# Lane numbers, a unit matrix and zeros in a PSUM bank, in a graph network's edge loops on Trainium2

**Profiler page.** The page is one execution under the profiler, slowest core; times in us unless marked ns, Lnnn a source line. Parts: engine busy times, 40 slices in busy tenths (PEclk is TensorE's granted clock), DMA queues, the critical chain, the costliest instruction groups (busy, mean ns, idle before and its releaser), DMA issues. The chain is left out here.

```text
span 9059.0 us, 172600 instructions
## 1 busy us (share of the span) xinstructions
PE 6437.7 (71%) x29604; PEld 5123.3 (57%) x29605; DVE 5894.2 (65%) x18020; ACT 2567.4 (28%) x6875; POOL 6592.5 (73%) x6759
## 2 busy tenths in 40 slices
PE   6555555555688888888788888888745666666657
PEld 4443333333455555555588888887635555555555
DVE  4444444444566666666688888888845666666667
ACT  3111111111011111111355555555433333333322
POOL 6777777777777777777677777777667777777752
PEclk7556666666555555555555555555556777777778
DMA  5222222222222222222355555555435665666653
GB/s 196 60 64 64 64 64 64 65 64 62 52 61 62 62 62 62 62 62 62 96 136 137 136 136 136 136 137 136 121 78 129 152 150 144 155 150 149 149 135 78
DMA packets 1031683, 926.16 MB, mean 102 GB/s; under 512 B 210913, under 2 KB 911477, under 8 KB 1031495
## 3 DMA queue, kind: packets, MB, share of 16 engines
q0 software_dynamic: 214496, 443.25, 17.7%
q1 hardware_dynamic: 627671, 341.67, 14.8%
q10 hardware_dynamic: 189400, 139.98, 7.5%
HBM read 734.34 MB, written 192.49 MB: 102 GB/s over the span
## 5 line engine op out<-in xcount | busy, mean ns | idle before, releaser
L597 PE MATMUL stage_ps_agg<-stage_hot,stage_msg 128*128 128x128 f32 x6656 | 1562.7, 409 | 1349.4 <-DMA stage_msg<-xt,stage_index 1004.4
L597 PEld LDWEIGHTS stage_ps_agg<-stage_hot,stage_msg 128*128 128x128 f32 x6656 | 1355.4, 302 | 1632.4 <-issue 624.3
L1613 POOL DMA_INDIRECT slots<-big,stage_index x1664 | 1656.3, 995 | 512.5 <-issue 449.9
L586 POOL DMA_INDIRECT stage_msg<-xt,stage_index x1664 | 1624.6, 976 | 530.0 <-issue 472.3
L1157 POOL DMA_INDIRECT big<-q,stage_index x1664 | 1594.4, 958 | 546.9 <-issue 490.2
L586 POOL DMA_INDIRECT stage_msg<-xt_next,stage_index x1664 | 1601.9, 963 | 531.1 <-issue 513.7
L621 DVE TENSOR_TENSOR big<-big,stage_ps_agg 128x128 f32 x3328 | 952.6, 286 | 1432.0 <-PE stage_ps_agg L597 1072.2
L575 ACT ACTIVATE stage_index<-big 128x4 int32 (+1 forms) x832 | 170.2, 205 | 3698.9 <-PE stage_ps_agg L597 3655.7
L1656 PE MATMUL stage_ps_val<-nodes_a,big 128*128 x3328 | 665.6, 362 | 506.1 <-ACT big L1576 481.7
L1656 PEld LDWEIGHTS stage_ps_val<-nodes_a,big 128*128 128x128 f32 x3328 | 566.2, 257 | 549.8 <-issue 544.5
L1666 PE MATMUL stage_ps_sums<-stage_hot,big 128*128 128x128 f32 x4160 | 737.1, 343 | 107.5 <-DVE big L1784 101.4
(11 more groups left out here) (302 smaller groups left out, 9639.0 us busy)
## 6 DMA issues: line engine op xcount, KB each, us to landing
big<-slots SPq DMA_DIRECT2D x1976, 66.0 KB
big<-in_edge_attr_dram SPq DMA_DIRECT2D x1664, 64.0 KB
stage_trow<-targets ACTq DMA_DIRECT2D x830, 128.0 KB
stage_msg<-xt,stage_index POOLq DMA_INDIRECT x1664
stage_msg<-xt_next,stage_index POOLq DMA_INDIRECT x1664
big<-q,stage_index POOLq DMA_INDIRECT x1664
slots<-big,stage_index POOLq DMA_INDIRECT x1664
xt_next<-stage_xo SPq DMA_DIRECT2D x98, 256.0 KB, 2.9
```

What stands on the lines that cost most here:

```text
L586: pool.indirect_dma_start(self.msg[q][:, j, :], None, self.xt, bass.IndirectOffsetOnAxis(ap=self.index[q][:, j:j + 1], axis=0))\
L597: last = self.nc.tensor.matmul(self.ps[h][:, j, :], self.msg[q][:, j, :], self.hot[h][:, j, :], start=True, stop=True)
L1613: pool.indirect_dma_start(d["slots"], bass.IndirectOffsetOnAxis(ap=index[q][:, j:j + 1], axis=0), total[q][:, j, :], None).then_inc(s_sc[q ...
```

**Old kernel.**

| | us |
|---|---|
| median of 3 runs | 9071.17 (9058.99 to 9072.06) |
| the profiled execution, its own time and its span | 9059.0 and 9059.0 (the first of the three runs) |
| layer 1, layer 2, attention, scatter: from POOL's first to its last indirect DMA | 2131.4, 2108.7, 2101.4, 2163.5 |
| busy over the span | PE 6437.7, DVE 5894.2, ACT 2567.4, POOL 6592.5 |

**Task.**

```python
def _rgcn_layer(x, W, SW, b, src, dst, rel):            # twice, R = 8 relations
    xt = jnp.einsum('nd,rde->rne', x, W)
    msg = xt[rel, src]
    agg = jax.ops.segment_sum(msg, dst, num_segments=x.shape[0])
    return jax.nn.relu(agg + x @ SW + b)
...
scores = jnp.einsum('ehd,ehd->eh', q[src], k[tgt]) / np.sqrt(HD)     # 8 heads of 16
scores = scores + (curv @ Wc + bc)
...                                                     # softmax over the edges of a target
messages = (probs[:, :, None] * v[tgt]).reshape(scores.shape[0], -1)
out = jnp.zeros_like(x).at[src].add(messages)
```

**Modification.** The constants that VectorE's compares read are copied once, at the start of each layer and of the scatter, into a PSUM bank: columns 0 to 127 lane numbers, 128 to 255 the unit matrix, 256 to 383 zeros. The compares, `base`, and layer 1's clearing and keeping of half blocks then read them there. The other input of each compare stays in SBUF. The bank comes from two pairs that become single: `ps_rank` in layer 2 and `ps_prob` in the scatter (layer 1 had a bank free). In the scatter PE's turning of the next group's probabilities moves behind the values of this group. ACT clears `nodes_b` at the start of layer 1.

```diff
@@ class Layer
+        self.ps_const = m.ps("ps_const", [P, 512])
+        self.s_fixed = m.sem("a_fixed")
...
+    def fix_constants(self, v):
+        nc = self.nc
+        nc.vector.tensor_copy(self.ps_const[:, 0:P], self.t["iota"][:, :]).then_inc(self.s_fixed, 1)
+        nc.vector.tensor_copy(self.ps_const[:, P:2 * P], self.t["ident"][:, :]).then_inc(self.s_fixed, 1)
+        nc.vector.memset(self.ps_const[:, 2 * P:3 * P], 0.0).then_inc(self.s_fixed, 1)
+        v.wait_ge(self.s_fixed, 3)
@@ make_hot, make_block_hot
-            self.hot[x.slot(1, 2)][:, :, :], self.t["iota16"][:, :].unsqueeze(1).to_broadcast([P, G, P]),
+            self.hot[x.slot(1, 2)][:, :, :], self.ps_const[:, 0:P].unsqueeze(1).to_broadcast([P, G, P]),
...
-            self.block_hot[x.slot(1, 2)][:, :, :], self.t["iota16"][:, 0:W].unsqueeze(1).to_broadcast([P, G, W]),
+            self.block_hot[x.slot(1, 2)][:, :, :], self.ps_const[:, 0:W].unsqueeze(1).to_broadcast([P, G, W]),
@@ first_layer, ACT
             a.make_index(act, x)
+            if x.near == SLOTS - 1 and x.fixed():
+                act.wait_ge(s_const, 2)
+                nc.scalar.activation(t["nodes_b"], zero_rows[:, 0:1].to_broadcast([P, NP]), ACT.Copy)\
+                    .then_inc(s_clear, 1)
@@ first_layer, DVE
-        nc.vector.memset(t["nodes_b"], 0.0).then_inc(s_clear, 1)
+        a.fix_constants(v)
...
-                nc.vector.tensor_copy(t["nodes_b"][:, bass.ds(o, HALF)], zero_rows[:, 0:HALF]).then_inc(s_zero, 1)
+                zero = a.ps_const[:, 2 * P:2 * P + HALF]
+                nc.vector.tensor_copy(t["nodes_b"][:, bass.ds(o, HALF)], zero).then_inc(s_zero, 1)
                 v.wait_ge(s_xts, s + 1)
-                nc.vector.tensor_copy(t["nodes_a"][:, bass.ds(o, HALF)], xts[:, :]).then_inc(s_keep, 1)
+                nc.vector.tensor_tensor(t["nodes_a"][:, bass.ds(o, HALF)], xts[:, :], zero, ALU.max)\
+                    .then_inc(s_keep, 1)
@@ second_layer
-    ps_rank = [m.ps(f"ps_rank{h}", [P, 512]) for h in range(2)]
+    ps_rank = m.ps("ps_rank", [P, 512])
...
-                if x.edge(-2):
-                    pe.wait_ge(s_pick, x.at(-2) + 1)
+                if x.edge(-1):
+                    pe.wait_ge(s_pick, x.at(-1) + 1)
...
         link(nc.vector.tensor_reduce(t["part_count"][:, :], by_part(t["counts"]), AX.X, ALU.add))
+        a.fix_constants(v)
...
-                nc.vector.tensor_scalar(base[h][:, :], t["ident"][0:W, 0:W], begin[:, bass.ds(x.at(1), 1)], None,
+                nc.vector.tensor_scalar(base[h][:, :], a.ps_const[0:W, P:P + W], begin[:, bass.ds(x.at(1), 1)], None,
@@ scatter, PE
-            if x.edge(1):
-                h = x.slot(1, 2)
-                if x.edge(-1):
-                    pe.wait_ge(s_prob, x.at(-1) + 1)
-                ring_index(pe, s_scaled, x.at(1) + 1, passed)
-                nc.tensor.transpose(ps_p[h][:, 0:GH], scaled[h][:, :], t["ident"][0:GH, 0:GH]).then_inc(s_pp, 1)
             if x.edge():
...
                 last.then_inc(s_v, 1)
+            if x.edge(1):
+                h = x.slot(1, 2)
+                if x.edge():
+                    pe.wait_ge(s_prob, x.at() + 1)
+                ring_index(pe, s_scaled, x.at(1) + 1, passed)
+                nc.tensor.transpose(ps_p[:, 0:GH], scaled[h][:, :], t["ident"][0:GH, 0:GH]).then_inc(s_pp, 1)
@@ scatter, DVE
+        nc.vector.tensor_copy(ps_lane[:, 0:P], t["iota"][:, :]).then_inc(s_lane, 1)
+        v.wait_ge(s_lane, 1)
...
-                nc.vector.tensor_tensor(hot[h][:, :, :], t["iota"][:, :].unsqueeze(1).to_broadcast([P, SET, P]),
+                nc.vector.tensor_tensor(hot[h][:, :, :], ps_lane[:, 0:P].unsqueeze(1).to_broadcast([P, SET, P]),
```

More of the change, by code:

```diff
@@ L906, in group @@
                 pe.wait_ge(s_base, x.at() + 1)
-                if x.edge(-2):
-                    pe.wait_ge(s_pick, x.at(-2) + 1)
-                rank = ps_rank[h][:, 0:G * W].rearrange("p (j w) -> p j w", w=W)
+                if x.edge(-1):
+                    pe.wait_ge(s_pick, x.at(-1) + 1)
+                rank = ps_rank[:, 0:G * W].rearrange("p (j w) -> p j w", w=W)
                 nc.tensor.matmul(rank, ones[:, 0:P], base[h][:, :].unsqueeze(1).to_broadcast([W, G, W]),
@@ L1000, in group @@
                     v.wait_ge(s_kept, x.at())
-                nc.vector.tensor_tensor(pick[:, :, :], ps_rank[h][:, 0:G * W].rearrange("p (j w) -> p j w", w=W),
+                nc.vector.tensor_tensor(pick[:, :, :], ps_rank[:, 0:G * W].rearrange("p (j w) -> p j w", w=W),
                                         a.block_hot[h][:, :, :], ALU.mult).then_inc(s_pick, 1)
@@ L1495, in scatter @@
     offset = m.sb("offset", [W, P])
-    ps_p, ps_v = ([m.ps(f"{n}{h}", [P, 512]) for h in range(2)] for n in ("ps_prob", "ps_val"))
+    ps_p, ps_lane = m.ps("ps_prob", [P, 512]), m.ps("ps_lane", [P, 512])
+    ps_v = [m.ps(f"ps_val{h}", [P, 512]) for h in range(2)]
     ps_s = [m.ps(f"ps_sums{h}", [P, 1024]) for h in range(2)]
     (s_far, s_node, s_scale1, s_scale2, s_scaled, s_pp, s_prob, s_index, s_v, s_msg, minus_set,
-     s_place, s_hot, s_sum, s_acc, s_const, s_link, s_pairs, s_pair, s_clear, s_edge, passed) = (
+     s_place, s_hot, s_sum, s_acc, s_const, s_link, s_pairs, s_pair, s_clear, s_edge, passed, s_lane) = (
         m.sem("c_" + n) for n in (
@@ L1502, in scatter @@
             "msg", "minus", "place", "hot", "sum", "added", "const", "link", "pair_starts", "pair",
[L1503 removed]
+            "cleared", "edges", "passed", "lane"))
     s_pr, s_mk, s_tr, s_rows = ([m.sem(f"c_{n}{q}") for q in range(SLOTS)]
@@ L1584, in group @@
                     act.wait_ge(s_msg, x.at(-1) + 1)
-                nc.scalar.activation(prob[h][:, :], ps_p[h][:, 0:GH], ACT.Copy).then_inc(s_prob, 1)
+                nc.scalar.activation(prob[h][:, :], ps_p[:, 0:GH], ACT.Copy).then_inc(s_prob, 1)
                 if x.edge(1 - SLOTS):
```

**Outcome.** Change in run time: -1.7%.

| | before | after |
|---|---|---|
| median, us | 9071.61 (9058.99 to 9076.96, 4 runs) | 8923.35 (8920.98 to 8926.04, 4 runs) |
| span of the profiled execution | 9059.0 | 8922.3 |

The recorded ratio is 0.9834, 95% interval 0.9822 to 0.9845 (the two medians divided give 0.9837). The forecast was 8930 (8908 to 8978).

The account below looks back on a forecast made before the run. POOL's indirect DMAs and pauses were taken to bound all four loops. Layer 1 −53, layer 2 −30 and scatter −48 sum to −131 from 9059, giving 8928, predicted as 8930; range 8908 to 8978 with moved stalls.

Parts of the forecast that it names:

- POOL is the bound everywhere: All four edge loops: each lasts as long as POOL's own DMAs and 0.305 us pauses; every other engine has slack.
- Layer 1, −53: Layer 1: compares reading PSUM and the clearing on ACT remove 53.8 us of POOL's excess, less 1 for strays.
- The long MEMSET goes to ACT: Start of layer 1: moving the clearing off DVE saves 6.3 us, the overlapping DMA's excess over the median.
- Layer 2, −30: Layer 2: the two compares and `base` reading PSUM save 31 us, less 1 for set-up pieces that stay.
- Scatter, −48: Scatter: moving its wide compare's constant to PSUM takes 48 of 62.1 us excess; ends −59 to −40.
- so 14 us stay: Scatter: excess still caused by small operations keeping two SBUF inputs; the formula gives 18 us, scaled by 0.79.
- factor of 0.79: Measured excess over the random-meeting formula: 62.1 against 79 for the scatter's compare, 47.5 against 60 for layer 1's compares.
- Attention, 0 ± 5: Attention: code untouched, so no change, but its phases may fall differently, by ±5 us.
- A compare from PSUM costs the same; the starts are hidden: DVE compares stay at 0.69 us; new start-up work, including ACT's 5.61 to 8.2 us clearing, is covered by waits.
- One bank for the ranks, 0: Layer 2: single rank bank costs 0, with 0.72 us slack per group; rival of 200 us loss, 9128 us, chance 0.03.
- The later turning, 0 ± 3: Scatter: PE's later turning and the single probability bank delay work some 2 us, costing 0, ±3 us.
- The rule on the write interface: Skill rule making compares harmless to POOL, so the change brings 0; within the no-help rival, 9059 to 9072, chance 0.05.

**Why the prediction was right.**

- *POOL is the bound everywhere*: right. Three loops shortened by just what POOL's busy time lost (54.4, 31.3 and 53.1 us), and the pause stayed at 0.305 us, (2077.0 − 1570.2) / 1664 in layer 1.
- *Layer 1, −53*: measured −54.4. The sum was right, one part of it was not. "The long MEMSET goes to ACT: the DMA that overlapped it lasted 7.25 us" blamed the operation that overlapped. The runs show that a MEMSET holds nothing by itself, and that the compare queued behind it did; the term came out right because the same change took both away, and that is luck. Moving the MEMSET was unneeded: with it back on DVE, layer 1 was 2079.8 us long (120.3 to 2200.1), as much over 2077 as the untouched layer 2 of that run (2080.2). The Trainium skill's rule that a DVE instruction with at most one SBUF input outside the two-port modes (faster modes of single-input operations) does not contend ("SBUF — State Buffer", section "Who interferes with whom") was set aside for one row's overlap, and the MEMSET with PSUM compares behind it (first gather 0.94 us) agrees with the rule.
- *Layer 2, −30*: measured −31.3. *Scatter, −48*: measured −53.0. Of the step "so 14 us stay", 9.1 stayed. The size was got by a formula that doesn't hold, and that it came near is partly luck. Its factor of 0.79 "both times" charges all 62.1 us to L1769, though in the trace before 183 long DMAs with 56.9 us end with that compare (factor 0.72), and the same compares in layer 2 cost 31.1 of 60 (0.52). It takes the phases as random, and they are not.
- *Attention, 0 ± 5*: measured +2.9, within what its untouched code varies by.
- *A compare from PSUM costs the same; the starts are hidden*: right for the compares, 689 and 351 ns; `base` took 18 ns more. ACT's 5.73 us lies within the bounds 5.61 and 8.2.
- *One bank for the ranks, 0*: right, with little room. The prediction had the loss begin at 0.72 us of wait per group on average. With 0.68 us more on DVE the wait was 200.2 / 416 = 0.48 us on average, and 29 us of pauses came of it: it fell on 179 groups, up to 2.0 us at once, and an average hides that.
- *The later turning, 0 ± 3*: right; the scatter with its compare in SBUF is as long as before the change (2165.3 against 2163.5 us).
- *The rule on the write interface, from the same section of the Trainium skill, by which generating descriptors needs only that interface and `tensor_tensor` is harmless*: wrong here. The run with its result in PSUM and both inputs in SBUF held POOL for 19.0 us.

**What to carry to other kernels.**

Where GpSimd's indirect DMAs set the pace, compare the mean of such a DMA with its median: in this kernel the difference times the count is what VectorE's operations with two SBUF inputs took from the loop, and a copy within SBUF can do the same. Constants that only VectorE reads cost at most 23 ns more per operation in a PSUM bank here, and end it; begin with the longest operation. In layer 1 an added one of 0.43 us cost 19.0 us and one of 0.69 us 53.4. How much an operation costs hangs on when the DMAs start: the same wide compare took 46.4 us from layer 1 and 29.9 from layer 2. And when a long DMA overlaps some operation, ask which operation's end fits its end, not which one lies beside it.

**What the runs showed of the hardware that was not expected.**

- An operation with two SBUF inputs behind a MEMSET holds POOL's indirect DMA through the MEMSET as well. An addition of 228 ns behind a MEMSET of 485 ns cost 54.5 us over 1664 DMAs; 279 ns behind a compare that reads PSUM cost 10.1. Behind such a compare nothing is held ahead of the two-input operation (0 of 160 DMAs with the addition of 685 ns).
- Work that holds nothing can make dearer what does hold, by shifting it against the DMAs. In the kernel before with a reduction of 0.68 us more in layer 2, the compares there, unchanged, cost 1615.8 − 1570.8 = 45.0 us instead of 31.1. The rise lies with the narrow compare: 179 long DMAs with 32.4 us end with it, 79 with 7.6 us before, though it stands ahead of the reduction and not behind it. The wide compare's share fell from 21.3 to 12.9 us.
- In the layers and the scatter the hold ends the same way: the DMA ends 0.82 us (0.94 − 0.12; in the scatter 0.96 − 0.12) after the holding operation does, within 0.03 us, for all 186 long DMAs of layer 1 before the change. Behind attention's scans it is 0.76 us after the scan's recorded end (193 of 235).
